# Half-width passes, block turns on VectorE and moved stages in an FFN and recurrence kernel

**Trace summary.** How to read it: one execution, slowest core, us unless ns; L and a number is a source line. 1 busy time by engine, 2 the same in 40 slices (tenths; PEclk the granted TensorE clock), 3 DMA queues, 4 the chain that set the end, 5 groups by cost and what they waited for, 6 DMA issues and landing times.

```text
span 1744.8 us, 24735 instructions; the slowest of 8 cores (1736.4 to 1744.8 us)
## 1 busy us (share of the span) xinstructions
PE 1690.6 (97%) x8345; PEld 748.7 (43%) x8512; DVE 1009.1 (58%) x1507; ACT 563.4 (32%) x906; POOL 206.8 (12%) x188
## 2 busy tenths in 40 slices
PE   5999999999999999999997999999999999999998
PEld 2444444444444444444444443444444444444443
DVE  5733725517427336255263077778777877777885
ACT  2322213222222222132220156444434353534430
POOL 4000000000000000000011014222222222222000
PEclk9999999999999999999999999999999999999999
DMA  8991002011020010020377720121121212121112
GB/s 175 182 175 62 25 13 73 13 29 69 1 73 25 13 61 25 13 73 13 85 132 141 125 87 25 61 84 62 51 82 45 85 61 85 61 85 61 61 61 115
DMA packets 39243, 120.69 MB, mean 69 GB/s; under 512 B 4304, under 2 KB 12496, under 8 KB 36560
## 3 DMA queue, kind: packets, MB, share of 16 engines
q1 hardware_dynamic: 29904, 83.97, 13.9%
q0 software_dynamic: 9216, 35.14, 12.2%
HBM read 120.67 MB, written 33.55 MB: 88 GB/s over the span
## 4 chain that ended last, share of the span: by engine, by line
PE 92%; DMA 5%; issue 1%; ACT 1%; POOL 0%; DVE 0%; SPq 0%; ACTq 0%; POOLq 0%; DVEq 0%
PE ps L397 25%; PE ps L543 25%; PE ps L497 23%; PE ps L549 12%; PE ps L387 2%; PE ps L528 2%; DMA g<-gout 2%; DMA winT<-w_int 1%; DMA Wi<-wi 1%; PE ps L373 1%; PE ps L451 1%; PE ps L380 1%; DMA xh<-x 1%; PE ps L455 0%; PE ps L443 0%
## 5 line engine op out<-in xcount | busy, mean ns | idle before, releaser
L397 PE MATMUL ps<-xnT_s,Wi 128*128 128x512 bf16 x1999 | 451.7, 381 | 5.4 <-issue 2.2
L543 PE MATMUL ps<-xnTB,W_in 128*128 128x512 bf16 x1989 | 445.5, 379 | 8.9 <-issue 4.6
L497 PE MATMUL ps<-Wo,h 128*128 128x512 bf16 x1999 | 446.5, 379 | 2.6
L397 PEld LDWEIGHTS ps<-xnT_s,Wi 128*128 128x128 bf16 x2048 | 195.7, 98 | 255.6 <-issue 30.7
L543 PEld LDWEIGHTS ps<-xnTB,W_in 128*128 128x128 bf16 x2048 | 194.6, 98 | 257.5 <-issue 32.6
L497 PEld LDWEIGHTS ps<-Wo,h 128*128 128x128 bf16 x2048 | 199.0, 98 | 236.7 <-issue 2.4
L855 ACT ACTIVATE r<-ps 128x1024 bf16<-128x1024 f32 x128 | 130.8, 1023 | 327.7 <-PE ps L387 181.9
L549 PE MATMUL ps<-W_out,ybf 128*128 128x512 bf16 x1015 | 229.2, 379 | 0.5
L694 DVE SCALAR_TENSOR_TENSOR v<-ps,w2r 128x1024 bf16<-128x1024 f32 x128 | 150.8, 1220 | 113.6 <-PE ps L387 113.6
L361 POOL COPY hcar<-hb 128x1 f32<-128x1 f32 x112 | 161.9, 1445 | 437.3 <-DVE hb L804 437.3
L682 DVE TENSOR_TENSOR h<-r,w1r 128x1024 bf16<-128x1024 bf16 x128 | 87.3, 683 | 214.8 <-ACT r L855 214.7
(11 more groups left out here) (85 smaller groups left out, 818.2 us busy)
## 6 DMA issues: line engine op xcount, KB each, us to landing
xo<-x SPq DMA_DIRECT2D x32, 512.0 KB, 3.6
out<-xo SPq DMA_DIRECT2D x32, 512.0 KB, 2.6
xb<-x SPq DMA_DIRECT2D x28, 512.0 KB, 6.8
Wi<-wi POOLq DMA_DIRECT2D x16, 512.0 KB, 37.6
xnT<-xnT_s SPq DMA_DIRECT2D x8, 1024.0 KB, 7.0
Wo<-wo POOLq DMA_DIRECT2D x16, 512.0 KB, 81.9
g<-gout SPq DMA_DIRECT2D x16, 512.0 KB, 4.3
W_in<-w_in POOLq DMA_DIRECT2D x16, 512.0 KB, 7.5
```

What stands on the lines that cost most here:

```text
L397: mm = pe.matmul(bank(4 * (g % 2) + q), Wi[:, c:c + 128], xnT[:, kc * T:(kc + 1) * T], start=(opens and kc == 0), stop=(kc == KC - 1), ski ...
L497: mm = pe.matmul(bank(4 * half + b), h[:, fc * T + b * 128:fc * T + (b + 1) * 128], Wo[:, (32 * half + fc) * 512:(32 * half + fc + 1) * 51 ...
L543: mm = pe.matmul(bank(4 + j % 3), W_in[:, c:c + 128], xnTB[t % 2][:, kc * T:(kc + 1) * T], start=(kc == 0), stop=(kc == KC - 1))
```

**Timings so far.**

| what | before |
| --- | --- |
| time, median of 3 runs | 1746.68 us (1746.28 to 1747.05) |
| profiled execution, time | 1746.66 us |
| span of its slowest core | 1744.8 us |
| spans of all cores | 1736.4 to 1744.8 us |
| busy: TensorE / VectorE / ScalarE / GpSimd | 97% / 58% / 32% / 12% |
| TensorE's granted clock, mean | 0.997 |
| chain of waits: TensorE / DMA / issue / ScalarE | 92% / 5% / 1% / 1% |

**Task.**

```python
def _L0_attn_ref(x, W_in, W_xp, W_B, W_C, W_out, D, A_log):
    xi, z = jnp.split(x @ W_in, 2, axis=-1)
    proj = xi @ W_xp
    delta = jax.nn.softplus(proj[..., :1])
    B = proj[..., 1:1 + D_STATE] @ W_B
    C = proj[..., 1 + D_STATE:] @ W_C
    A_bar = jnp.exp(delta * -jnp.exp(A_log))
    h = _scan_recurrence(jnp.broadcast_to(A_bar, B.shape), B * xi)
    y = (C * h + D * xi) * jax.nn.silu(z)
    return y @ W_out

def _L0_ffn_ref(x, Wg, bg, Wi, Wo, A, B):
    scores = jax.nn.softmax(jnp.einsum('bsd,ed->bse', x, Wg) + bg, axis=-1)
    topv, topi = jax.lax.top_k(scores, 2)
    w = jnp.sum(jax.nn.one_hot(topi, E) * topv[..., None], axis=-2)
    base = jnp.einsum('bsd,fd->bsf', x, Wi)
    lora = jnp.einsum('bser,efr->bsef', jnp.einsum('bsd,erd->bser', x, A), B)
    h = jax.nn.relu(base[:, :, None, :] + lora)
    return jnp.einsum('bse,bsed->bsd', w, jnp.einsum('bsef,df->bsed', h, Wo))

xn = _layernorm(x)               # x: (8, 4096, 1024), float32
s = _L0_attn_ref(xn, ...)        # D_INNER 2048, D_STATE 64
g = _silu(_L0_ffn_ref(xn, ...))  # 4 experts, rank 4, F 4096
return x + s * g
```

**Modification.**

- Tiles 2 to 7 are no longer turned by TensorE. A normalized block of 128 tokens is stored to DRAM and read back in four quarters of rows, and VectorE turns it in 32x32 blocks straight into xnT_s (`quarters`, `turn`). The rows of all weights that meet xnT are permuted to suit on the host, and in tiles 0 and 1 the normalizing writes its result in that order.
- The low-rank pass and the delta pass use 64 columns of weights in place of 128: even and odd steps write the two halves of one bank, and VectorE adds the halves crosswise after a copy by ScalarE (`crosswise`).
- The folds stand in the second half of the second-last tile's down (0 to 3) and in the first half of the last one's (4 to 7), each with a bank of its own, and their weights are loaded in another order.
- The last four steps of each half of down run bank by bank.
- In the second half of the kernel the B and C pass for the next tile stands after pair 3, the delta pass after pair 4, the decay on ScalarE at the end of pair 5. The projections use banks 4 and 5 instead of three banks; bank 6 takes the raw passes.

```diff
 AT_LOW = 25
-AT_FOLD = 12
 AT_BC0 = 12
+AT_FOLD6 = {2: 0, 4: 1, 16: 2, 20: 3}
+AT_FOLD7 = {8: 4, 10: 5, 22: 6, 25: 7}
+TAIL = 28
...
+def quarters(n):
+    sp.wait_ge(s_xn, n + 1)
+    if n - 2 >= NP:
+        sp.wait_ge(s_tr, n - 1)
+    sp.dma_start(out=xq_d[n % 2], in_=xnb[n % 2][:]).then_inc(s_xs[n % 2], 16)
+    sp.wait_ge(s_xs[n % 2], 16 * ((n - NP) // 2 + 1))
+    for j in range(4):
+        sp.dma_start(out=xq[n % 2][32 * j:32 * j + 32, :].rearrange("r (a c) -> r a c", c=256),
+                     in_=xq_d[n % 2][:, 256 * j:256 * j + 256].rearrange("(a r) c -> r a c", r=32)
+                     ).then_inc(s_xq[n % 2], 16)
 for t in range(NT):
-    sp.wait_ge(s_xt, NB * (t + 1))
+    if t < 2:
+        sp.wait_ge(s_xt, NB * (t + 1))
+    else:
+        sp.wait_ge(s_tr, NB * (t + 1))
     sp.dma_start(out=xnT_d[t], in_=xnT[:]).then_inc(s_xst, 16)
     if t + 1 < NT:
         for b in range(NB):
             n = NB * (t + 1) + b
-            if n - 2 >= NB:
+            if b >= 2 and n - 2 >= NP:
+                quarters(n - 2)
+            elif n - 2 >= NB:
                 sp.wait_ge(s_xn, n - 1)
             load_x(n)
+        if t > 0:
+            quarters(NB * (t + 2) - 2)
+            quarters(NB * (t + 2) - 1)
...
-pool.wait_ge(s_tr, NB * NT)
+pool.wait_ge(s_xs[0], 16 * ((NB * NT - NP) // 2))
+pool.wait_ge(s_xs[1], 16 * ((NB * NT - NP) // 2))
 pool.dma_start(out=Wxp[:], in_=wxp_d).then_inc(s_wxp, 16)
 pool.wait_ge(s_xn, NB * NT)
 load_wint(0)
 load_wint(1)
+for kc in range(2, 6):
+    pool.wait_ge(s_fold, kc - 1)
+    load_wint(kc)
 for mc in range(MC):
     if mc % 2 == 0:
         pool.wait_ge(s_upq, NG * (NT - 1) + mc // 2 + 1)
-    if mc == MC - 2:
-        pool.wait_ge(s_xl[0], 16)
+    if mc == MC - 1:
+        for kc in range(6, KC):
+            pool.wait_ge(s_fold, kc - 1)
+            load_wint(kc)
     pool.dma_start(out=W_in[:, mc * 2048:(mc + 1) * 2048], in_=win_d[mc]).then_inc(s_wi[mc], 16)
 pool.wait_ge(s_tile, 9 * NT)
 pool.dma_start(out=WBC[:], in_=wbc_d).then_inc(s_wbc, 16)
-for kc in range(2, KC):
-    pool.wait_ge(s_fold, kc - 1)
-    load_wint(kc)
 pool.wait_ge(s_dn, 8 * (NT - 1) + 4)
...
     pool.tensor_copy(hcar[:, mc:mc + 1], hb[n % 2][:, T - 1:T]).then_inc(s_hc, 1)
-if mc == 9 and t + 1 < NT:
+if mc == 11 and t + 1 < NT:
     softplus(t + 1)
...
 def low(t, bk):
-    pe.wait_ge(s_xt, NB * (t + 1))
+    if t < 2:
+        pe.wait_ge(s_xt, NB * (t + 1))
+    else:
+        pe.wait_ge(s_tr, NB * (t + 1))
     for kc in range(KC):
-        mm = pe.matmul(bank(bk), Apad[:, kc * 128:(kc + 1) * 128], xnT[:, kc * T:(kc + 1) * T],
-                       start=(kc == 0), stop=(kc == KC - 1))
+        j = kc % 2
+        mm = pe.matmul(bank(bk)[64 * j:64 * j + 64, :], Apad[:, kc * 64:(kc + 1) * 64],
+                       xnT[:, kc * T:(kc + 1) * T], start=(kc < 2), stop=(kc >= KC - 2),
+                       tile_position=(0, 64 * j), skip_group_check=True)
     mm.then_inc(s_low, 1)
...
     pe.wait_ge(s_wit[kc % 2], 16 * (kc // 2 + 1))
-    if kc >= 4:
-        pe.wait_ge(s_fcp, 2 * (kc - 3))
     for i in range(MC):
-        mm = pe.matmul(bank(4 + kc % 4)[:, 0:129], winT[kc % 2][:, i * 128:(i + 1) * 128],
+        mm = pe.matmul(bank(kc)[:, 0:129], winT[kc % 2][:, i * 128:(i + 1) * 128],
                        Wxp[:, i * 129:(i + 1) * 129], start=(i == 0), stop=(i == MC - 1))
     mm.then_inc(s_fold, 1)
-def raw_bc(t):
+def raw_bc(t, bk):
     pe.wait_ge(s_xl[t % 2], 16 * (t // 2 + 1))
     for kc in range(KC):
-        mm = pe.matmul(bank(0), WproBC[:, kc * 128:(kc + 1) * 128], xnTB[t % 2][:, kc * T:(kc + 1) * T],
+        mm = pe.matmul(bank(bk), WproBC[:, kc * 128:(kc + 1) * 128], xnTB[t % 2][:, kc * T:(kc + 1) * T],
                        start=(kc == 0), stop=(kc == KC - 1))
     mm.then_inc(s_bcm, 1)
+def raw_delta(t, bk):
     for kc in range(KC):
-        mm = pe.matmul(bank(1), WproD[:, kc * 128:(kc + 1) * 128], xnTB[t % 2][:, kc * T:(kc + 1) * T],
-                       start=(kc == 0), stop=(kc == KC - 1))
+        j = kc % 2
+        mm = pe.matmul(bank(bk)[64 * j:64 * j + 64, :], WproD[:, kc * 64:(kc + 1) * 64],
+                       xnTB[t % 2][:, kc * T:(kc + 1) * T], start=(kc < 2), stop=(kc >= KC - 2),
+                       tile_position=(0, 64 * j), skip_group_check=True)
     mm.then_inc(s_dlm, 1)
+def down_pass(half, fc, b):
+    return pe.matmul(bank(4 * half + b), h[:, fc * T + b * 128:fc * T + (b + 1) * 128],
+                     Wo[:, (32 * half + fc) * 512:(32 * half + fc + 1) * 512],
+                     start=(fc == 0), stop=(fc == 31), skip_group_check=True)
...
             pe.wait_ge(s_v2, 16 * t + 16)
+        if fc == AT_TR[0] and t == 0:
             transposes(NB * (t + 1), 4)
             transposes(NB * (t + 1) + 1, 5)
-        if fc == AT_TR[1]:
+        if fc == AT_TR[1] and t == 0:
             transposes(NB * (t + 1) + 2, 6)
             transposes(NB * (t + 1) + 3, 7)
         if fc == AT_LOW:
             low(t + 1, 4)
-    elif fc >= AT_FOLD and fc % 2 == 0 and (fc - AT_FOLD) // 2 < KC:
-        if fc == AT_FOLD:
+    elif fc in AT_FOLD7:
+        if AT_FOLD7[fc] == 4:
             pe.wait_ge(s_v2, 16 * t + 16)
-        fold((fc - AT_FOLD) // 2)
+        fold(AT_FOLD7[fc])
     if fc % 2 == 0:
-        pe.wait_ge(s_h, 16 * t + fc // 2 + 1)
+        pe.wait_ge(s_h, 16 * t + fc // 2 + 1 if fc < TAIL else 16 * t + 16)
 else:
+    if t == NT - 2 and fc in AT_FOLD6:
+        if AT_FOLD6[fc] == 0:
+            pe.wait_ge(s_g, 8 * t + 4)
+        fold(AT_FOLD6[fc])
     if fc == AT_BC0 and last:
         pe.wait_ge(s_g, 8 * t + 4)
-        raw_bc(0)
+        raw_bc(0, 0)
+        raw_delta(0, 1)
 if t == 0 and fc % 4 == 0:
     pe.wait_ge(s_wo[8 * half + fc // 4], 16)
-for b in range(NB):
-    mm = pe.matmul(bank(4 * half + b), h[:, fc * T + b * 128:fc * T + (b + 1) * 128],
-                   Wo[:, (32 * half + fc) * 512:(32 * half + fc + 1) * 512],
-                   start=(fc == 0), stop=(fc == 31), skip_group_check=True)
-    if fc == 31:
+if fc < TAIL:
+    for b in range(NB):
+        down_pass(half, fc, b)
+elif fc == TAIL:
+    for b in range(NB):
+        for f in range(TAIL, 32):
+            mm = down_pass(half, f, b)
         mm.then_inc(s_dn, 1)
...
 def bc(t, p):
     if p == 0:
         pe.wait_ge(s_bcr, t + 1)
         if t == 0:
             pe.wait_ge(s_wbc, 16)
-            pe.wait_ge(s_dl, 2)
-    elif p == 5 and t + 1 < NT:
-        pe.wait_ge(s_bcr, t + 2)
-        pe.wait_ge(s_dl, 4 * (t + 1) + 2)
+            pe.wait_ge(s_dls, 2)
     if 8 * t + p > 0:
...
 j = 2 * (MC * t + mc) + k
-if j >= 3:
-    pe.wait_ge(s_xze, j - 2)
+if j >= 2:
+    pe.wait_ge(s_xze, j - 1)
 else:
     pe.wait_ge(s_g, 8 * (NT - 1) + 4 + j + 1)
 if t == 0 and k == 0:
     pe.wait_ge(s_wi[mc], 32)
 for kc in range(KC):
     c = mc * 2048 + k * 1024 + kc * 128
-    mm = pe.matmul(bank(4 + j % 3), W_in[:, c:c + 128], xnTB[t % 2][:, kc * T:(kc + 1) * T],
+    mm = pe.matmul(bank(4 + k), W_in[:, c:c + 128], xnTB[t % 2][:, kc * T:(kc + 1) * T],
                    start=(kc == 0), stop=(kc == KC - 1))
...
     xz(t, 2 * p + i, 1)
+if p == 3 and t + 1 < NT:
+    pe.wait_ge(s_dls, 2 * (t + 1))
+    if t == 0:
+        pe.wait_ge(s_g, 8 * NT)
+    raw_bc(t + 1, 6)
 if p == 4 and t + 1 < NT:
-    pe.wait_ge(s_bce, 4 * (8 * t + p + 1))
-    raw_bc(t + 1)
+    pe.wait_ge(s_bcr, t + 2)
+    raw_delta(t + 1, 6)
 if t > 0:
...
     dve.wait_ge(s_rs, n + 1)
-    if n >= 2:
+    if n - 2 >= NP:
+        dve.wait_ge(s_xs[n % 2], 16 * ((n - 2 - NP) // 2 + 1))
+    elif n >= 2:
         dve.wait_ge(s_tr, n - 1)
     src = xh[n] if n < NB else xb[n % 2]
-    dve.tensor_scalar(xnb[n % 2][:], src[:], mv[:, 2 * (n % NB):2 * (n % NB) + 1],
+    xn_o, xn_i = xnb[n % 2][:], src[:]
+    if n < NP:
+        xn_o = xnb[n % 2].rearrange("p (k j c) -> p j k c", j=4, c=32)
+        xn_i = src.rearrange("p (j k c) -> p j k c", j=4, c=32)
+    dve.tensor_scalar(xn_o, xn_i, mv[:, 2 * (n % NB):2 * (n % NB) + 1],
                       rstd[:, n % NB:n % NB + 1],
                       op0=ALU.subtract, op1=ALU.mult).then_inc(s_xn, 1)
+def turn(n):
+    t, b = divmod(n, NB)
+    dve.wait_ge(s_xq[n % 2], 64 * ((n - NP) // 2 + 1))
+    if b == 0:
+        dve.wait_ge(s_xst, 16 * t)
+        dve.wait_ge(s_upq, NG * t)
+    dve.transpose(xnT.rearrange("p (k t) -> p k t", t=T)[:, :, b * 128:(b + 1) * 128]
+                  .rearrange("p k (a r) -> p a k r", r=32),
+                  xq[n % 2].rearrange("p (a k c) -> p a k c", a=4, c=32)).then_inc(s_tr, 1)
...
+def crosswise(dst, bk, part, signal):
+    for j in range(2):
+        o = 64 - 64 * j
+        dve.tensor_tensor(dst[64 * j:64 * j + 64, :], bank(bk)[o:o + 64, :], part[64 * j:64 * j + 64, :],
+                          op=ALU.add).then_inc(signal, 1)
+def low_sum(t, bk):
+    dve.wait_ge(s_lp, t + 1)
+    crosswise(lowsb, bk, lowp, s_lsb)
 def gate(t):
-    dve.wait_ge(s_lsb, t + 1)
+    dve.wait_ge(s_lsb, 2 * (t + 1))
```

(104 more changed lines are left out.)

**Estimate beforehand.** TensorE was taken to bound both halves, busy 97% of the span. Transposes -12, folds' wait -12.5, column pairs -12, second-half waits +20 and folds' bank waits +1.5 gave -15: 1731 us, range 1714 to 1748.

**Outcome.** Run time went up by 0.8%.

| what | before | changed |
| --- | --- | --- |
| time, median of 4 runs | 1746.87 us | 1760.36 us (1759.64 to 1762.89) |
| ratio to before, 95% interval | | 1.008 (1.0062 to 1.0097) |
| profiled execution, time | 1746.66 us | 1760.62 us |
| span of its slowest core | 1744.8 us | 1759.1 us |
| busy: TensorE / VectorE / ScalarE / GpSimd | 97% / 58% / 32% / 12% | 96% / 60% / 31% / 10% |

The changed kernel is 0.8% slower, not 0.9% faster. Some executions of a kernel take several per cent longer, with a lower granted clock on the cores of one die or both, and every time and ratio here is of the others alone.

What follows compares the result with a forecast made beforehand.

Steps and rivals of the forecast that it cites:

- The chain against the work over it: Second half, end of pair 5: TensorE stands 2.8 us in six tiles, 6.3 in the first; 23 us against about 3 before.
- what follows a wait: Second half, TensorE's waits for xis: counted at their own length, 20 us more than before, with no lower clock added.
- block turns in time in all six tiles: First half: VectorE's block turns need two DRAM trips, some 6 us, and should just be done before the low-rank pass.
- its rival: Column pairs run serially (12 us back), turned blocks come 2 to 3 us late in six tiles (15 us): 1758 us; slower 0.09.
- Transposes off TensorE: First half: six of eight tiles lose 32 transposes each, 2.0 us of TensorE a tile, taken as 12 us saved.
- Column pairs: Low-rank and delta passes: 64-column matmuls run in pairs, saving about 0.75 us in each of 16 passes, 12 us.
- The folds' wait of 12.5 us: Folds waiting for weights in one place: spread over two tiles with earlier loads, nearly all 12.5 us goes.

**Why the prediction was wrong.**

The prediction gave 1731 us, a gain of 15. Measured were 1760.36 us, a loss of 13.5. The main cause of the loss: in the second half of the kernel, ScalarE's decay chain now stands at the end of pair 5, where TensorE has only two projection banks and 7.7 us of work over a chain of some 11 us. It waits seven times, 28.2 us in all, and comes back from each wait at a lower granted clock. With the decay's work cut out, the kernel took 1717.03 us, 43.3 us less, and with the whole second half put back as it was, 1727.83 us, 32.5 us less.

**The chain against the work over it.** The prediction said that xis is out 10.5 us after the last projection, that TensorE has 7.7 us of work till then, and that it would stand 2.8 us in six tiles and 6.3 in the first, 23 us. The mechanism held: the waits are 3.57 and 6.84 us, 28.2 in all. They are 0.8 and 0.5 us longer each. Part of it is that the wait for GpSimd's addition inside the chain was 1.79 us in a later tile of the changed kernel and 1.50 in the first, and the price was read from the first tile. The B and C products cover 0.54 us in place of the 0.8 assumed, and the next projection starts 0.15 us after the eviction ends. Two runs show that the wait is the chain less the work over it: with the B and C pass (1.73 us) placed over the decay the six waits became 1.61 us, and with a third projection bank instead 1.84.

**The step that failed: what follows a wait.** The prediction put down each wait at its own length. The rows show more. After one of the waits the granted clock was 0.81 and 0.85 in two stretches of 5 us, a mix of TensorE's two levels, 1.2 and 2.4 GHz, and 1.00 before and behind them; after each of the seven waits the next sixteen matmuls took 4.8 to 6.4 us in place of 3.45. Over the seven that is 13.9 us. Why the six equal waits were followed by losses of 1.3 to 2.9 us stays open. Windows of the changed kernel that hold the tiles of the second half have 0.97 to 0.98, where before they had 1.00. Waits of 1.61 us (in the run with the B and C pass over the decay) and of 1.84 us (in that with three banks) were followed by no such loss: taking 13.4 us of waits away brought 24.6 us. The Trainium skill, "TensorE: Matmul & The Clock Gate", section "Why this matters for your kernels", warns of idle gaps between bursts of matmuls; the trace agrees, with 13.9 us lost behind 28.2 us of waits. The kernel before had shown it too: its fold after the 8.31 us wait took 1.68 us to the next start, and the others 0.95.

```profile
949.88 1.89 PE L443 MATMUL ps<-Wxp,winT 128*128 128x129 bf16 x16 [8.31 <-DMA winT<-w_int]
951.56 2.40 PE L497 MATMUL ps<-Wo,h 128*128 128x512 bf16 x7
```

**The step that failed: block turns in time in all six tiles.** They were in five of them, with 0.6 to 1.6 us to spare between the end of the last turn and the low-rank pass. In the sixth, the turns for the last tile, the pass waited 9.1 us. The prediction gave such a delay only as a general lateness of 2 to 3 us in its rival. The cause is a collision that the change makes itself: the folds were moved up, so 1.5 MB of their weights are issued in the same 2 us as the last read-back of 256 KB, whose slowest quarter then landed after 12.5 us, where the median is 2.1. With those loads held back until the last turn, and folds 0 to 3 placed later, the slowest quarter landed after 2.0 us, the wait was gone and the kernel took 1748.20 us, some 12 us less: the 9.1, 2.6 of lower clock after it, and the 0.5 that the folds had waited. Which of the three loads delays the read-back was not separated.

**What held.** Transposes off TensorE: predicted 12 us for six tiles. From one low-rank pass to the next a tile of the first half took 119.44 us before and 117.01 after, 2.43 less, of which 0.75 are the low-rank pass, so 1.7 a tile and 10 in all. The 2.0 us a tile that the prediction read from the starts was high: sixteen transposes took 0.89 us to the next start, 1.78 a tile. Column pairs: the low-rank pass takes 0.98 us from start to next start in place of 1.73, as forecast, and the delta pass 0.99. The Trainium skill, "TensorE: Matmul & The Clock Gate", section "Part 3: Packing small matmuls — row/col tiling", has matmuls that need only part of the array's rows or columns run concurrently, each at a tile position of its own; this trace agrees for two groups of 64 columns and 128 rows, with 0.98 us for eight in place of 1.73. The folds' wait of 12.5 us fell to 0.5. Up to the first B and C product the kernel is 19.4 us ahead, and with the second half put back as it was it took 0.9896 of the time of the kernel before.

**The sum.** Between the forecast of -15 and the measured +13.5 lie 28.5 us. The waits in the second half cost 5.2 us more than forecast and the clock after them 13.9, the late turn 9.1 and its clock 2.6, and the transposes gave 1.9 less: some 33 us. Against that stand terms that came out better: the lower clock after the folds' old wait is gone (1.2 us), the folds wait 0.5 us for their banks in place of 1.5, the waits of the kernel before that went away in the second half were 4.2 us in place of 3, and up to the low-rank pass for the second tile the changed kernel gains 1.2 us, 0.5 more than one narrower pass brings. That makes 29 us, within 1 us of the difference.

**What to carry to other kernels.**

Before a serial chain of another engine is moved, count what TensorE may do until it needs the first buffer that the chain holds back: banks in rotation times the time of one, and whatever else stands there. Where the difference is a wait, look in the trace for what TensorE's matmuls cost after a wait of that length, and add it: here a wait of 3.57 us cost 4.9 to 6.5 us, and one of 1.61 us cost 1.6. A transfer with little slack must also be read against every other load that the same change moves.

**What the runs showed of the hardware.**

- After the seven waits of 3.57 and 6.84 us TensorE's next sixteen matmuls took 4.8 to 6.4 us in place of 3.45 (granted clock 0.81 and 0.85 in the two windows of 5 us after one of them); after twelve waits of 1.61 and 1.84 us, in the two kernels that shortened the wait, there was no such loss.
- The 64 KB transfers, four of which bring a block of 256 KB back, landed in 2.1 us by the median, and the slowest in 12.5 us beside 1.5 MB of weights that GpSimd's queue issued in the same 2 us; with these out of the way each took at most 2.0 us in that tile.
- VectorE's transpose of 128x1024 bf16 in 32x32 blocks took 1.24 us, 128x512 took 0.71 in both f32 and bf16: it goes by elements and not by bytes.
